# A selective scan in blocks of 512 columns instead of 1024, in a feed-forward, state-space, feed-forward layer

### What does this kernel compute?

```python
x = x + 0.5 * ffn(layernorm(x))          # blockwise FP4 rounding of x, h and the weights
x = x + attn(layernorm(x))               # the mixer below
x = x + 0.5 * ffn(layernorm(x))

def step(h, inp):                        # over the tokens; h is (512 channels, 16 states)
    u_t, d_t, B_t, C_t = inp
    dA = exp(d_t[:, :, None] * A[None])
    h = dA * h + (d_t * u_t)[:, :, None] * B_t[:, None, :]
    y = einsum('bdn,bn->bd', h, C_t)
    return (h, y)
```

### What was edited?

`scan` takes one block (512 columns) and one decay bank, in place of two. Each ScalarE decay then waits for the scan that last read its own bank, and `carry` and `turn_h` count four scans for each state instead of two. In the planner a scan is a step of 1130 ns in place of 2210, and the way to pick a plan is another: all plans are replayed once undisturbed, and the best 12 are replayed under eight phases of the clock window, seven of them with seeds of their own, that scale each step outside TensorE by 0.98 to 1.04 and add 0.75 to 1.5 of its lag. In the replay of each plan before, the lag was scaled by one factor for all steps, and there were three phases.

```diff
--- before.py
+++ after.py
@@ -60,7 +60,7 @@
 
 
 CLOCK_WINDOW_NS, CLOCK_SHARE, PACES_BACK = 3413, 0.41, (1.1, 1.15, 1.2, 1.25, 1.3, 1.4)
-REPLAYS = ((0, 1.0), (1100, 1.15), (2200, 1.3))
+SHORT_LIST, REPLAYS = 12, ((0, 0), (450, 1), (900, 2), (1350, 3), (1800, 4), (2250, 5), (2700, 6), (3150, 7))
 
 
 class Clock:
@@ -367,13 +367,13 @@
                 for d in range(half * ND // 2, (half + 1) * ND // 2):
                     c = ND * m + d - NDEC
                     step("ACT", 613, "decay", m, d,
-                         after=[sp(u, half if u == 0 else 1), ("DVE", "scan", c // ND, c % ND * 2 // ND), ("DVE", "clear_first")])
-                step("DVE", 2210, "scan", m, half, after=[("ACT", "decay", m, d), ("POOL", "carry_in" if u % PER_SEQ else "feed", m, half)])
+                         after=[sp(u, half if u == 0 else 1), ("DVE", "scan", c // ND, c % ND), ("DVE", "clear_first")])
+                    step("DVE", 1130, "scan", m, d, after=[("ACT", "decay", m, d), ("POOL", "carry_in" if u % PER_SEQ else "feed", m, half)])
             if u % PER_SEQ + 1 < PER_SEQ:
-                step("ACT", 100, "carry", m, after=[("DVE", "scan", m, 1)])
+                step("ACT", 100, "carry", m, after=[("DVE", "scan", m, ND - 1)])
             for k in range(UK):
                 t = UK * m + k - len(TURNED)
-                step("PE", 470, "turn_h", m, k, after=[("DVE", "scan", m, 1), (reader(t % UK), "accumulate", t // UK, t % UK)] +
+                step("PE", 470, "turn_h", m, k, after=[("DVE", "scan", m, ND - 1), (reader(t % UK), "accumulate", t // UK, t % UK)] +
                      [("ACT", "skip", 0, ND - 1)] * (t < 0))
                 step(reader(k), 570 if k in KEPT else 663, "accumulate", m, k,
                      after=[("PE", "turn_h", m, k), ("ACT", "skip", u, ND - 1)] + [("PE", "keep", m - 1, k)] * (k in KEPT))
@@ -427,8 +427,11 @@
                     waiting[k[0]].append((at[k], -rank[k], k))
         return {k: starts[k] + took[k] for k in steps}, order
 
-    def replay(order, phase, late):
-
+    def replay(order, phase, seed):
+
+        rng = np.random.default_rng(seed)
+        off = dict(zip(steps, rng.uniform(0.98, 1.04, len(steps))))
+        late = dict(zip(steps, rng.uniform(0.75, 1.5, len(steps))))
         clock, port_free, free = Clock(phase), 0, dict.fromkeys(ENGINES, 0)
         queues = {e: [(e, *k) for k in order[e]] for e in ENGINES}
         at, ends = dict.fromkeys(ENGINES, 0), {}
@@ -440,7 +443,7 @@
             for k, hop in steps[key][2].items():
                 if k not in ends:
                     return None
-                when = max(when, ends[k] + (hop and hop + late * steps[k][1]))
+                when = max(when, ends[k] + (hop and hop + late[k] * steps[k][1]))
             return when
 
         heads = {e: ready(e) for e in ENGINES}
@@ -448,7 +451,7 @@
             _, when, e = min((max(t, port_free) if queues[e][at[e]] in on_port else t, t, e) for e, t in heads.items() if t is not None)
             key = queues[e][at[e]]
             when = max(when, port_free) if key in on_port else when
-            ends[key] = free[e] = clock.run(when, steps[key][0]) if e == "PE" else when + steps[key][0]
+            ends[key] = free[e] = clock.run(when, steps[key][0]) if e == "PE" else when + off[key] * steps[key][0]
             if key in on_port:
                 port_free = free[e]
             at[e] += 1
@@ -463,7 +466,8 @@
         for _ in range(ROUNDS):
             rank, _ = plan(needs, nexts, rank, pace)
             rank, order = plan(nexts, needs, rank, pace, Clock())
-            plans.append((sum(replay(order, *how) for how in REPLAYS), len(plans), order))
+            plans.append((replay(order, *REPLAYS[0]), len(plans), order))
+    plans = [(sum(replay(order, *how) for how in REPLAYS), n, order) for _, n, order in sorted(plans)[:SHORT_LIST]]
     return min(plans)[2], uses
 
 
@@ -1014,7 +1018,7 @@
                         a.wait_ge(S["cleared"], 1)
                     if c >= NDEC:
 
-                        a.wait_ge(S["scan_done"], (c - NDEC) * 2 // ND + 1)
+                        a.wait_ge(S["scan_done"], c - NDEC + 1)
                     A.activation(decay[:, c % NDEC, 1:], delta[:, u % 2, d, 1:], ACT.Exp, scale=a_neg[:, d, n:n + 1])\
                         .then_inc(S["decay_done"], 1)
 
@@ -1024,7 +1028,7 @@
 
                 def carry(m):
                     n = m % NS
-                    a.wait_ge(S["scan_done"], 2 * (m + 1))
+                    a.wait_ge(S["scan_done"], ND * (m + 1))
                     A.activation(carry_sb[:, :, n:n + 1], state[:, m % NST, :, UT - 1:], ACT.Copy)\
                         .then_inc(S["carry_done"], 1)
 
@@ -1191,7 +1195,7 @@
                         t.wait_ge(*freed("skip", 0, ND - 1))
                     for d in range(ND):
                         if k == 0:
-                            t.wait_ge(S["scan_done"], 2 * m + d * 2 // ND + 1)
+                            t.wait_ge(S["scan_done"], ND * m + d + 1)
                         last = T.transpose(bank(TURNED[k % len(TURNED)])[:, d * P:(d + 1) * P],
                                            state[:, m % NST, d, k * P:(k + 1) * P], ident[:, :])
                     last.then_inc(S["hT_ps"], 1)
@@ -1411,14 +1415,12 @@
                         v.wait_ge(S["u_done"], ND)
                         V.tensor_tensor(du[:, 0, of], delta[:, 0, of], u_act[:, of, :], ALU.mult).then_inc(S["du_done"], 1)
 
-                def scan(m, half):
-                    of = slice(half * ND // 2, (half + 1) * ND // 2)
-                    at = (ND * m + half * ND // 2) % NDEC
-                    v.wait_ge(S["decay_done"], ND * m + of.stop)
-                    v.wait_ge(S["drive_done"], 2 * m + half + 1)
-                    V.tensor_tensor_scan(flat(state[:, m % NST, of, :]), flat(decay[:, at:at + ND // 2, :]),
-                                         flat(state[:, m % NST, of, :]), 0.0, ALU.mult, ALU.add)\
-                        .then_inc(S["scan_done"], 1)
+                def scan(m, d):
+                    c = ND * m + d
+                    v.wait_ge(S["decay_done"], c + 1)
+                    v.wait_ge(S["drive_done"], 2 * m + d * 2 // ND + 1)
+                    V.tensor_tensor_scan(state[:, m % NST, d, :], decay[:, c % NDEC, :], state[:, m % NST, d, :], 0.0,
+                                         ALU.mult, ALU.add).then_inc(S["scan_done"], 1)
 
                 def clear_first():
                     v.wait_ge(*freed("project_dt", 0, ND - 1))
```

### Where does the old version spend its time?

One profiled execution on the slowest core, in us unless ns is written; L12 is line 12 of the kernel. 1 busy time (PEld: TensorE's weight loads), 2 busy tenths in 40 slices (PEclk: granted clock), 3 DMA queues, 4 the chain that ended last, 5 costly groups with the idle time before them and its releaser, 6 DMA issues.

```text
span 892.5 us, 9728 instructions; the slowest of 8 cores (888.2 to 892.5 us)
## 1 busy us (share of the span) xinstructions
PE 705.6 (79%) x2900; PEld 439.9 (49%) x2900; DVE 801.4 (90%) x1051; ACT 491.3 (55%) x1018; POOL 486.4 (54%) x357
## 2 busy tenths in 40 slices
PE   0679998686679678886787797789598969889896
PEld 0356646444246455653355464436355645556664
DVE  6798878899999999998999999998999999999873
ACT  3736565873485455584586449657455445553331
POOL 2624313855367865585558956454985656560311
PEclk9999989798779789997999698898679988999998
DMA  8100010100000100000100110110001100100000
GB/s 260 10 0 2 0 38 0 48 24 25 25 24 12 37 24 24 25 25 24 38 24 12 36 36 25 30 26 24 30 25 41 30 25 30 36 7 7 12 13 19
DMA packets 20389, 25.65 MB, mean 29 GB/s; under 512 B 5536, under 2 KB 11552, under 8 KB 20336
## 3 DMA queue, kind: packets, MB, share of 16 engines
q1 hardware_dynamic: 20336, 25.02, 9.6%
HBM read 22.79 MB, written 2.23 MB: 28 GB/s over the span
## 4 chain that ended last, share of the span: by engine, by line
PE 33%; DVE 32%; issue 17%; ACT 12%; POOL 4%; DMA 1%; DVEq 0%; POOLq 0%; SPq 0%; ACTq 0%
DVE state L1419 11%; PE ps L1259 10%; PE ps L1286 6%; DVE y L1442 6%; PE ps L1195 6%; DVE conv L1365 3%; ACT ps L1018 2%; PE ps L1173 2%; PE ps L1205 2%; PE ps L1232 2%; POOL state L822 1%; ACT summed L915 1%; PE ps L1149 1%; PE ps L1271 1%; ACT kept L1040 1%
## 5 line engine op out<-in xcount | busy, mean ns | idle before, releaser
L822 POOL TENSOR_TENSOR state<-du,b_sb 128x1024 f32<-128x1024 f32 x128 | 306.1, 2413 | 175.4 <-PE ps L1195 163.8
L1419 DVE TENSOR_TENSOR_SCAN state<-ps,state 128x1024 f32<-128x1024 f32 x128 | 291.8, 2280 | 7.8 <-ACT ps L1018 7.4
L1195 PE MATMUL ps<-ident,state 128*128 128x128 f32 x1024 | 185.8, 311 | 99.2 <-DVE y L1442 74.6
L1195 PEld LDWEIGHTS ps<-ident,state 128*128 128x128 f32 x1024 | 132.8, 157 | 208.9 <-DVE y L1442 129.1
L1018 ACT ACTIVATE ps<-delta,a_neg 128x511 f32<-128x511 f32 x256 | 167.0, 682 | 119.4 <-DVE state L1419 117.9
L1259 PE MATMUL ps<-wgu,xqT 128*128 128x352 f32 x512 | 181.2, 482 | 12.3 <-ACT xqT L1055 6.6
L1442 DVE SCALAR_TENSOR_TENSOR y<-ps,csb,y 128x512 f32<-128x512 f32 x192 | 141.5, 737 | 22.8 <-PE ps L1195 22.3
L1259 PEld LDWEIGHTS ps<-wgu,xqT 128*128 128x128 f32 x512 | 93.9, 199 | 65.2 <-issue 27.5
L1286 PE MATMUL ps<-wd,hqT 128*128 128x256 f32 (+1 forms) x384 | 105.8, 412 | 6.9 <-ACT hqT L1093 6.8
L855 POOL TENSOR_TENSOR hq<-hq,h_scale 128x704 f32<-128x704 f32 x32 | 48.3, 1511 | 99.3 <-DVE hq L595 99.3
L1286 PEld LDWEIGHTS ps<-wd,hqT 128*128 128x128 f32 (+1 forms) x384 | 72.2, 201 | 36.3 <-issue 14.0
(11 more groups left out here) (149 smaller groups left out, 1007.7 us busy)
## 6 DMA issues: line engine op xcount, KB each, us to landing
b_sb<-b_rows SPq DMA_DIRECT2D x64, 256.0 KB, 3.1
tokens<-in_L_attn_x SPq DMA_DIRECT2D x4, 512.0 KB, 9.9
out<-tokens SPq DMA_DIRECT2D x16, 128.0 KB, 1.7
win<-in_L_attn_w_in SPq DMA_DIRECT2D x1, 1024.0 KB, 10.7
y<-in_L_ffn_w_down SPq DMA_DIRECT2D x1, 704.0 KB, 8.6
delta<-in_L_ffn_w_gate SPq DMA_DIRECT2D x1, 512.0 KB, 5.4
du<-in_L_ffn_w_up SPq DMA_DIRECT2D x1, 512.0 KB, 8.9
wout<-in_L_attn_w_out SPq DMA_DIRECT2D x1, 512.0 KB, 10.3
```

The lines of the kernel that those rows point to most:

```text
L822: ins = G.tensor_tensor(state[:, m % NST, of, :], du[:, u % 2, of, :], b_sb[:, m % NB, :].unsqueeze(1).to_broadcast([P, ND // 2, UT]), ALU ...
L1195: last = T.transpose(bank(TURNED[k % len(TURNED)])[:, d * P:(d + 1) * P], state[:, m % NST, d, k * P:(k + 1) * P], ident[:, :])
L1419: V.tensor_tensor_scan(flat(state[:, m % NST, of, :]), flat(decay[:, at:at + ND // 2, :]), flat(state[:, m % NST, of, :]), 0.0, ALU.mult, ...
```

### How long did it take before?

| | before |
|---|---|
| median of 3 runs, us | 895.08 |
| lowest and highest, us | 894.7, 929.95 |
| profiled execution: its time / its span, us | 894.26 / 892.5 |
| mean granted TensorE clock (share of full) | 0.898 |
| VectorE busy | 801.4 us, 90% |
| TensorE busy | 705.6 us, 79% |
| ScalarE, GpSimd busy | 491.3 us, 486.4 us (55%, 54%) |
| scans on VectorE | 128, 291.8 us, 2280 ns each |

### What happened to the run time?

The edit cost 1.3% of the run time.

| | before | changed |
|---|---|---|
| median, us | 894.89 (4 runs) | 908.32 (4 runs) |
| ratio, 95% interval | | 1.0134 [1.0097, 1.0172] |
| profiled execution: its time / its span, us | 894.26 / 892.5 | 905.25 / 903.5 |
| spans of the eight cores, us | 888.2 to 892.5 | 893.0 to 903.5 |
| VectorE busy / idle in the slowest core, us | 801.4 / 91.1 | 811.6 / 91.9 |

The ratio is that of the undisturbed runs; the times of single runs also hold executions in which one die's clock was low. It makes the change 12 us slower, where 6 us faster was forecast. Idle is span less busy. The slowest core's span grew by 11.0 us: VectorE has 10.2 us more of work, and its idle time is not 14 us less but 0.8 us more.

A forecast was written before the change was run, and what follows sets the result against it. VectorE was taken to bind the kernel where the change acts. From 895.1 us, 7.7 for splits was added, 7 for decay waits and 7 for transpose waits taken off: 888.8, said as 889 us; range 879 to 898 us.

The forecast's parts named there:

- What bounds the kernel: From 150 to 740 us VectorE, busy 552.65 of 590 us, binds; only added VectorE time or filling its 37 idle us counts.
- The price of the split: On VectorE, 128 scans of 1024 columns become 256 of 512, each split costing 0.06 us: 7.7 us more.
- the looser ring of decay and scan: Decay on ScalarE, scan on VectorE: about 3.8 us ring halves, recovering 7 of VectorE's 7.4 us of decay waits.
- ScalarE's waits for scans: On ScalarE, 117.9 us of waiting for scans will largely go, but ScalarE does not bind.
- The new order: All work planned anew with looser rings and more disturbed replays: 7 of VectorE's 22.3 us of transpose waits recovered.
- Head and tail: Start and end of the kernel, VectorE idling 29 and 25 us: they hold few scans and hardly change.
- The other side: Strongest case for a loss: new order gains nothing, splits cost about 0.12 us each, 15 us less 7 of decay waits: 903 us.

### Why was the prediction wrong?

**What bounds the kernel.** The prediction took VectorE as the bound, so that only added VectorE work or filled VectorE idle time counts. That held: with each of the 128 scans split in two and nothing else changed, VectorE's busy time rose 8.1 us and the kernel slowed by 6.6 us (ratio 1.0074 [1.0056, 1.0092]).

**The price of the split.** Forecast at 0.06 us a split, 7.7 us in all, from the 2.19 us between the starts of a 1024-column scan and the next instruction. Measured, with each scan split and nothing else changed: 0.063 us a split in busy time, and 2.25 us from start to next start for two scans of 512. Right. The Trainium skill, "VectorE: DVE Perf Modes", section "The TRN2 errata — SBUF-src ops pay a fixed extra latency per instruction", says that a large tile pays its latency once and many small tiles pay it per tile. This case agrees in direction, with 0.06 us for the second of two abutting scans.

**What the looser ring of decay and scan gives back.** This is the step that failed. With a decay bank released by each scan of 512, and all the work planned anew, the prediction took 14 us off VectorE's idle time, 7 of the 7.4 us that it waited for decays and 7 of the 22.3 us that it waited for transposes. The changed kernel recovered none: it waits 6.0 us for decays and 22.5 us for transposes, and its VectorE idle time is 91.9 us against 91.1. Three things were wrong in it.

- A recovered wait was counted as recovered time. In a kernel with each scan split and the order of all the work kept as before, the change's finer waits (a scan waits for its own decay alone, and a decay for the scan of its own bank) took the decay wait from 7.2 to 1.6 us, but the wait for transposes rose from 23.3 to 26.3 us. The mean of the eight cores came down by 4.0 us (897.5 to 893.5), and the slowest core, which is the measured time, not at all that could be measured (ratios 1.0074 and 1.0070). Why none of it reached the slowest core is not shown. The forecast that ScalarE's waits for scans would largely go was wrong too: 79.9 us are left of 117.9 in the old order, and 144.1 in the changed kernel.
- The new order was counted as a gain only. The order of all the work is planned anew when a step's cost or the choice among plans changes, and it can come out worse. It did, by about 6 us: 12.0 us in all, less the 6.3 us by which the kernel with the split and the finer waits in the old order is slower.
- The gain was put too high even for a good order. The best of the four plans that were run with scans of 512 brought VectorE's idle time from 91.1 to 83.3 us, 7.8 us of the 14, and the kernel came out level with the one before.

**Head and tail.** The prediction said that VectorE's idle time there, 29 us before 150 us and 25 us after 740 us, would hardly change. The first did not (28.5 us); the second grew to 28.7 us. The stretch after the last unit's mixer is summed up grew from 77.0 to 95.2 us, as three more feed-forward tiles were left for it, while the sum itself came 7 us sooner (808.3 against 815.5). Of the 18.2 us, 14.5 are VectorE work that was moved there and 3.8 are its idle time; the busiest engine there is TensorE (90%). With the old order and the same scans and waits, this stretch stayed at 77.0 us with 24.4 us idle, against the changed kernel's 28.2.

**The other side.** The strongest way to a loss was told as "the new order gains nothing" with 0.12 us a split, 903 us. The order did worse than nothing; the price of the split was put twice too high, and there was no term for an order that is worse. The measured 908 us lies beyond it and outside the range. The two errors of that sum, a split too dear and a gain of 7 us on decay waits that did not come, lie in opposite directions.

**The main cause.** The change slows the kernel by 1.34% (12 us). Splitting 128 scans costs 6.6 us in the old order, 6.3 us with the finer waits, and the order that was planned for the change adds 5.7 us in place of repaying this. The second part is no property of block scans. Four plans (orders of all the work, as the planner on the host fixes them), all with scans of 512 and the same finer waits, gave ratios of 0.9987, 1.0016, 1.0134 and 1.0190; the change happened to take the third of these, and that is bad luck. With the first of them the split is repaid in full and the kernel is level with the one before, not faster. With scans of 1024 too, the next plan of the list was 6.5 us slower than the one in use. What in a plan makes the difference is read from the traces. Up to the point where the last unit's mixer is summed up, VectorE idles 57 us in the two good plans, 63.7 us in the changed kernel and 71.5 us in the slowest. In one pair it is seen most plainly: two plans that end their mixers at the same 808 us differ by 7.1 us in the VectorE work done by then, and by 7.7 us at the end. That reading was not tested by moving tiles by hand.

### What carries over to other kernels?

- When a change passes through a planner, first measure it in the old order, and then a few plans on either side. Here plans that the model put within 11 us of each other lay 18 us apart on the chip, more than the effect of the change itself.
- Where an engine is 90% busy, its small waits are not a sum to be collected. Finer waits took 5.6 us of one wait away and gave 3.0 us to the next, and nothing measurable reached the slowest core; added instructions, on the other hand, arrived at the end with 6.6 of their 8.1 us.
- A wait that shrinks can shorten the average core and not the slowest. Look at all eight spans before a change of waits is called worthless (here 4.0 us on the mean of the cores).
- Cut the trace where the bounding stage ends, and compare the idle time on each side and not the lengths alone. Here the last stretch grew by 18.2 us, but 14.5 of them were work that had left the stretch before.

### What did the runs show of the hardware?

A scan's cost is nearly all columns: 2280 ns for 1024 and 1209 for 512 make 2.09 ns a column, and leave 0.14 us. The Trainium skill gives 0.96 GHz as VectorE's clock ("VectorE: DVE Perf Modes", section "The TRN2 errata — SBUF-src ops pay a fixed extra latency per instruction") and says that the scan's program runs at half throughput ("DVE: opcode table, instruction layouts, handler registers and perf-mode slots", section "Datapath and trigger behaviour"). Two cycles a column would by these be 2.08 ns, an estimate, and the measured 2.09 ns agree.

The split's busy time does not account for all that VectorE gained in the changed kernel (811.6 us, and 809.5 with the split alone). Some of its other instructions took longer: the convolution taps 811 ns instead of 745 on average, the products "u_act" 874 instead of 702. It is not the new order as such that does this, as with the old order and the finer waits VectorE is busy 811.9 us and its products take 806 ns. What counts is what GpSimd does at the time. The longest of the changed kernel's products, beside the GpSimd feed under way when it started:

```profile
567.10 2.51 POOL L826 TENSOR_TENSOR state<-du,b_sb 128x1024 f32<-128x1024 f32 x1 [9.24 <-PE ps L1199]
567.32 2.83 DVE L1382 SCALAR_TENSOR_TENSOR u_act<-tanh_u_sb,conv 128x512 f32<-128x512 f32 x1
```

And a product with no GpSimd work beside it:

```profile
417.29 0.66 DVE L1382 SCALAR_TENSOR_TENSOR u_act<-tanh_u_sb,conv 128x512 f32<-128x512 f32 x1
```

The slow product ended 0.55 us after the feed did (570.16 against 569.61 us), as if it had stood still until then. In the kernel before, the two split kernels in the old order and the changed one, 43 products on all cores took over 0.9 us, and every one of them ended 0.55 us after the end of the GpSimd instruction that was under way when it started; in the other four kernels none took that long. Both inputs of a product lie in SBUF. The additions to "y", which read one input from PSUM, kept their mean in all eight kernels (734 to 738 ns), while that of the taps, with both in SBUF, ran from 745 to 826 ns. So an order alone can add VectorE work, by what it puts beside GpSimd's: the kernel with scans of 1024 and the next plan has the same VectorE instructions as the kernel before, and 4.4 us more of VectorE work. No run isolated this by moving GpSimd's work.

In the last stretch TensorE's clock is part of the price. The changed kernel, in windows near its end (the clock is the column after POOL):

```profile
860.00:880.00 20.00, 18.96 (x77) 12.34 (x76) 14.86 (x26) 6.29 (x15) 3.47 (x3) 1.00 0.04 14
880.00:886.00 6.00, 4.14 (x20) 2.68 (x18) 5.27 (x10) 1.39 (x2) 1.39 (x1) 0.99 0.07 23
886.00:892.00 6.00, 5.48 (x13) 3.70 (x12) 0.51 (x1) 0.43 (x2) 1.39 (x1) 0.50 0.00 0
```

And two groups of 12 down-projection matmuls from its timeline, before and after the clock fell:

```profile
880.20 2.95 PE L1290 MATMUL ps<-wd,hqT 128*128 128x256 f32 x12
...
886.61 5.78 PE L1290 MATMUL ps<-wd,hqT 128*128 128x256 f32 x12 [0.52 <-ACT hqT L1097]
```

The granted clock was 1.00 (2.4 GHz) while TensorE was busy, and 0.50 (1.2 GHz) from 886 to 892 us, after the stretch from 880 to 886 us in which TensorE had gaps (4.14 of 6 us busy). The same 12 matmuls took 5.78 us instead of 2.95, and VectorE waited 5.92 us for them. This does not set the changed kernel apart from the others. In the kernel before, the clock fell as well (1.00 from 872 to 880 us and 0.71 from 880 to 892), and in the fastest of the four plans the last two such groups took 5.79 and 4.84 us.
